# The last part of a fused attention and experts kernel: rows sorted by gather, output rows scattered, projection work between the last attention blocks

## The diff under test

Three things are changed.

1. The second item of projection weights (WO + 1) gets a place of its own, `late`, in room that the experts' weights take later. It is loaded in the ninth group of attention, and cut in eight pieces, four on ScalarE and four on VectorE, in groups 11 to 14.
2. The first projection step is split over its token tiles and put between the last three half groups of values.
3. `x` after attention is stored to a DRAM tensor. The sorting matrix multiplies two columns of names (token number, expert number); from the result GpSimd gathers the rows of `x` and of the bias in sorted order by indirect DMA and adds them. Expert steps add onto that, and each of four finished sorted tiles is scattered by indirect DMA to its rows of the output. The transposes of the choice and of `perm`, the bias matmuls, the 32 matmuls back and the last VectorE additions are gone.

```diff
 sp:
             for g in range(G):
+                if g == 9:
+                    sp.wait_ge(scored, 64)
+                    sp.dma_start(late, stream[WO + 1]).then_inc(ring_in[1], 16)
                 for u in range(8):
                     turn_p(g, g % 2, u)
+            sp.wait_ge(pv_done, 2 * G - 3)
+            load_item(WO + 2, 0)
             for u in range(4):
                 sp.wait_ge(p_landed[u], 16 * G)
-            load_item(WO + 1, 1)
-            sp.wait_ge(pv_done, 2 * G - 3)
-            load_item(WO + 2, 0)
...
             for t in range(T):
-                sp.wait_ge(result, t + 1)
-                sp.dma_start(out[t * P:(t + 1) * P, :], x_res[:, t, :]).then_inc(out_stored, 16)
-            sp.wait_ge(out_stored, 16 * T)
+                sp.wait_ge(xn_ready, 2 * T + t + 1)
+                sp.dma_start(x_rows[t * P:(t + 1) * P, :], x_res[:, t, :]).then_inc(x_stored, 16)
 pool:
-            pool.wait_ge(perm_ready, T)
-            nc.gpsimd.memset(ys, 0.0).then_inc(ys_zero, 1)
+            pool.wait_ge(x_stored, 16 * T)
+            pool.wait_ge(index_ready, 2)
+            for i in range(T):
+                nc.gpsimd.indirect_dma_start(ys[:, i * D:(i + 1) * D], None, x_rows,
+                                             bass.IndirectOffsetOnAxis(row_of[:, i:i + 1], 0)).then_inc(x_sorted[i], 16)
+                nc.gpsimd.indirect_dma_start(bias_s[:, i * D:(i + 1) * D], None, bias_in,
+                                             bass.IndirectOffsetOnAxis(expert_of[:, i:i + 1], 0)).then_inc(
+                                                 bias_sorted[i], 16)
+            for i in range(T):
+                rows = slice(i * D, (i + 1) * D)
+                pool.wait_ge(x_sorted[i], 16)
+                pool.wait_ge(bias_sorted[i], 16)
+                nc.gpsimd.tensor_tensor(ys[:, rows], ys[:, rows], bias_s[:, rows], ALU.add).then_inc(ys_ready, 1)
+            for i in range(T):
+                pool.wait_ge(e_added, EXPERTS + i)
+                nc.gpsimd.indirect_dma_start(out, bass.IndirectOffsetOnAxis(row_of[:, i:i + 1], 0),
+                                             ys[:, i * D:(i + 1) * D], None).then_inc(out_stored, 16)
+            pool.wait_ge(out_stored, 16 * T)
 act:
+            def late_hi_piece(p):
+                act.wait_ge(ring_in[1], 8 * WO)
+                nc.scalar.activation(chunks(late_hi)[:, p, :], chunks(late)[:, p, :], ACT.Copy,
+                                     scale=W_SCALE).then_inc(cut_hi, 1)
             for g in range(G):
                 for u in range(8):
                     attend(g, u)
+                    if 11 <= g < 11 + C and u == 3:
+                        late_hi_piece(g - 11)
...
-            o_cut(1, 1)
+            act.wait_ge(cut_lo, C * (WO + 2))
...
-            for t in range(T):
-                act.wait_ge(perm_turned, t + 1)
-                nc.scalar.activation(permT[:, t, :], bank[4 + t][:].bitcast(F16)[:, 0:512], ACT.Copy).then_inc(
-                    permT_ready, 1)
-            for t in range(T):
-                act.wait_ge(e_added, EXPERTS + t)
-                nc.scalar.activation(ys_hi[:, t, :], ys[:, t * D:(t + 1) * D], ACT.Copy).then_inc(ys_hi_cut, 1)
 dve:
+                    if 11 <= g < 11 + C and u == 6:
+                        late_lo_piece(g - 11)
...
+            nc.vector.tensor_copy(names[:, :, 0], sort_c[:, SC_PLACE:SC_PLACE + T])
+            nc.vector.tensor_copy(names[:, :, 1], first[:]).then_inc(named, 1)
             for t in range(T):
                 nc.vector.tensor_scalar(perm[:, t, :], iota, place[:, t:t + 1], None, ALU.is_equal).then_inc(
                     perm_ready, 1)
-            dve.wait_ge(choice_turned, 1)
-            nc.vector.tensor_copy(oneT, bank[2][0:EXPERTS, :].rearrange("e (t n) -> e t n", t=T)).then_inc(
-                choice_T, 1)
+            dve.wait_ge(indexed, 1)
+            of = bank[3][:, 0:2 * T].rearrange("p (t k) -> p t k", t=T)
+            nc.vector.tensor_copy(row_of, of[:, :, 0]).then_inc(index_ready, 1)
+            nc.vector.tensor_copy(expert_of, of[:, :, 1]).then_inc(index_ready, 1)
...
             for n in range(STEPS):
                 e = step_expert(n, mybir.EngineType.DVE)
                 rows = ys[:, bass.ds((n - e) * D, D)]
+                dve.wait_ge(ys_ready, min(n + 1, T))
                 dve.wait_ge(e_unit, n + 1)
                 wait(dve, e_added, n)
                 nc.vector.scalar_tensor_tensor(rows, bank[n % 4][:], step_mask[:, n:n + 1], rows, ALU.mult,
                                                ALU.add).then_inc(e_added, 1)
-                if n >= EXPERTS:
-                    ys_lo_part(n - EXPERTS)
-            ys_lo_part(T - 1)
-            for t in range(T):
-                dve.wait_ge(moe_out, t + 1)
-                nc.vector.tensor_tensor(x_res[:, t, :], bank[4 + t][:], x_res[:, t, :], ALU.add).then_inc(result, 1)
 pe:
-            for g, pair in ((G - 2, 1), (G - 1, 0), (G - 1, 1)):
-                spread_sums(g, pair)
-                for c in range(KT):
-                    values(g, g % 2, pair, c)
+            last_values(G - 2, 1)
             pe.wait_ge(masked, 8 * G)
-            o_step(0, 0, start=True)
+            o_step(0, 0, start=True, tiles=[0])
+            last_values(G - 1, 0)
+            o_step(0, 0, start=True, tiles=[1, 2])
+            last_values(G - 1, 1)
+            o_step(0, 0, start=True, tiles=[3])
             o_step(1, 1)
...
+                    if part is xn_hi and c == 0:
+                        pe.wait_ge(named, 1)
+                        for i in range(T):
+                            for t in range(T):
+                                mm = nc.tensor.matmul(bank[3][:, 2 * i:2 * i + 2], perm[:, t, i * P:(i + 1) * P],
+                                                      names[:, t, :], start=(t == 0), stop=(t == T - 1),
+                                                      skip_group_check=True)
+                        mm.then_inc(indexed, 1)
...
-            for i in range(T - 2):
-                pe.wait_ge(ys_lo_cut, i + 1)
-                for t in range(T):
-                    back(t, i)
-            pe.wait_ge(ys_lo_cut, T)
-            for t in range(T):
-                back(t, T - 2)
-                back(t, T - 1).then_inc(moe_out, 1)
```

More of the change, by code:

```diff
@@ L134, in kernel_program @@
         pT = [at(kib, 2 * KT * 512, F16).rearrange("p (x n) -> p x n", x=2 * KT) for kib in (88, 188, 196, 16)]
+        late = at(24, ITEM, F32)
+        late_hi, late_lo = at(40, ITEM, F16), at(44, ITEM, F16)
         we_hi = at(24, EXPERTS * ITEM, F16)
@@ L144, in kernel_program @@
         ys = at(132, T * D, F32)
-        ys_hi = at(140, T * D, F16).rearrange("p (t d) -> p t d", t=T)
-        ys_lo = at(144, T * D, F16).rearrange("p (t d) -> p t d", t=T)
+        bias_s = at(164, T * D, F32)
         perm = at(188, T * 512, F16).rearrange("p (t n) -> p t n", t=T)
-        permT = at(192, T * 512, F16).rearrange("p (t n) -> p t n", t=T)
-        ident_h = at(196, P, F16)
         before = at(197, P, BF16)
-        oneT = at(198, T * P, F16)[0:EXPERTS, :].rearrange("e (t n) -> e t n", t=T)
-        bias_f = at(200, D, F32)[0:EXPERTS, :]
-        bias_hl = [at(202, D, F16)[0:EXPERTS, :], at(203, D, F16)[0:EXPERTS, :]]
+        names = at(163, T * 2, F16).rearrange("p (t k) -> p t k", t=T)
+        row_of = at(198, T, I32)
+        expert_of = at(199, T, I32)
+        x_rows = nc.dram_tensor("x_rows", [B * S, D], F32).ap()
         def sb(name, shape, dtype):
@@ L209, in kernel_program @@
         mask_loaded = sem("mask_loaded")
-        bias_loaded = sem("bias_loaded")
+        x_stored = sem("x_stored")
+        x_sorted = [sem(f"x_sorted{i}") for i in range(T)]
+        bias_sorted = [sem(f"bias_sorted{i}") for i in range(T)]
+        named = sem("named")
+        indexed = sem("indexed")
+        index_ready = sem("index_ready")
         ring_in = [sem("ring_in0"), sem("ring_in1")]
@@ L284, in kernel_program @@
         chosen = sem("chosen")
-        choice_turned = sem("choice_turned")
-        choice_T = sem("choice_T")
         sort_loaded = sem("sort_loaded")
@@ L291, in kernel_program @@
         perm_ready = sem("perm_ready")
-        perm_turned = sem("perm_turned")
-        permT_ready = sem("permT_ready")
         sort_hi = sem("sort_hi")
@@ L298, in kernel_program @@
         steps_ready = sem("steps_ready")
[L299 to L303, removed]
+        ys_ready = sem("ys_ready")
         e_unit = sem("e_unit")
@@ L407, in _ @@
             for g in range(G):
+                if g == 9:
+                    sp.wait_ge(scored, 64)
+                    sp.dma_start(late, stream[WO + 1]).then_inc(ring_in[1], 16)
                 for u in range(8):
                     turn_p(g, g % 2, u)
+            sp.wait_ge(pv_done, 2 * G - 3)
+            load_item(WO + 2, 0)
             for u in range(4):
                 sp.wait_ge(p_landed[u], 16 * G)
-            load_item(WO + 1, 1)
```

(42 more changed lines are left out.)

## The computation

```python
x = x + matmul(fake_quant(layernorm(x)), fake_quant(ctx))                    # 1
x = x + gated_ffn(layernorm(x))                                              # 2, hidden 1376, 4-bit weights
n = layernorm(x)                                                             # 3, 32 heads of 128, 8 key/value heads
q, k, v = rmsnorm(n @ Wq.T), rmsnorm(ctx @ Wk.T), ctx @ Wv.T                 # 512 context rows per batch
x = x + (softmax(q @ k.T / sqrt(128) + mask) @ v) @ Wo.T
n = layernorm(x)                                                             # 4, 8 experts, one for each token
e = argmax(n @ gate_w.T + gate_b)
x = x + n @ expert_w[e].T + expert_b[e]
```

## Where the time went without the edit

| | before |
|---|---|
| time, median of 3 (lowest to highest) | 628.78 us (625.96 to 630.03) |
| profiled execution: its own time, span | 628.5 us, 626.5 us |
| PE, DVE, ACT, POOL busy, share of the span | 96%, 73%, 65%, 42% |
| chain that ended last | PE 71%, DVE 12%, ACT 9%, DMA 4% |
| one piece of a weight cut: ACT high half L521, DVE low half L816, mean | 615 ns, 743 ns |
| load of one 1 MB item, issue to landing, median | 5.1 us |
| SyncE's transposes L403 from 439.25 us on | 26 in 36.92 us |
| first sorting matmul; sorting; first expert matmul | 576.88 us; 8.08 us; 585.85 us |
| 132 expert matmuls, PE | 28.63 us |

### Its profile

How to read it: one execution, slowest core, us unless ns; L and a number is a source line. 1 busy time by engine, 2 the same in 40 slices (tenths; PEclk the granted TensorE clock), 3 DMA queues, 4 the chain that set the end, 5 groups by cost and what they waited for, 6 DMA issues and landing times.

```text
span 626.5 us, 10473 instructions
## 1 busy us (share of the span) xinstructions
PE 598.7 (96%) x3022; PEld 288.1 (46%) x3022; DVE 455.7 (73%) x1083; ACT 404.5 (65%) x1115; POOL 261.7 (42%) x203
## 2 busy tenths in 40 slices
PE   9999999999998999998899999999996999996997
PEld 7545444444443444443344455445452444444443
DVE  5898885666677678877899999999884635477433
ACT  4878245455564677778999999999991534433200
POOL 0490014244420246555988888888871000003000
PEclk9999999999999999999999999999998999997999
DMA  8921203344411289895999999999999555510001
GB/s 260 421 98 67 68 1 126 126 167 167 167 38 64 50 190 211 190 216 102 190 187 191 187 181 190 181 191 179 179 191 229 209 213 194 209 67 1 1 2 67
DMA packets 179612, 93.54 MB, mean 149 GB/s; under 512 B 170344, under 2 KB 170472, under 8 KB 175728
## 3 DMA queue, kind: packets, MB, share of 16 engines
q1 hardware_dynamic: 178992, 91.97, 60.3%
q10 hardware_dynamic: 576, 1.05, 0.5%
HBM read 50.00 MB, written 1.05 MB: 81 GB/s over the span
## 4 chain that ended last, share of the span: by engine, by line
PE 71%; DVE 12%; ACT 9%; DMA 4%; issue 3%; SPq 1%; POOL 0%; ACTq 0%; DVEq 0%
PE bank L1316 65%; ACT arena L743 3%; DMA arena<-arena 2%; DMA arena<-in_stream 2%; ACT arena L738 2%; PE bank L1535 2%; ACT bank L541 2%; PE bank L1637 1%; PE bank L1668 1%; DVE ln_st L820 1%; DVE arena L848 1%; DVE arena L816 1%; DVE arena L826 1%; DVE arena L968 1%; DVE arena L856 1%
## 5 line engine op out<-in xcount | busy, mean ns | idle before, releaser
L1316 PE MATMUL bank<-arena 128*128 128x512 f16 (+1 forms) x2448 | 542.8, 380 | 13.9 <-DMA arena<-arena 6.4
L1316 PEld LDWEIGHTS bank<-arena 128*128 128x128 f16 (+1 forms) x2448 | 237.5, 98 | 297.3 <-issue 15.0
L493 POOL TENSOR_TENSOR arena<-arena 128x512 f16<-128x512 f32 x128 | 148.5, 1161 | 30.8 <-ACT arena L738 25.2
L1161 DVE CUSTOM_DVE_ANT_0 arena<-bank,arena 128x512 f32<-128x512 f32 x128 | 87.9, 687 | 13.9 <-PE bank L1316 8.8
L816 DVE SCALAR_TENSOR_TENSOR arena<-arena 128x512 f16<-128x512 f32 (+1 forms) x104 | 71.7, 743 | 35.5 <-ACT arena L521 35.5
L743 ACT ACTIVATE arena<-arena,lift 128x512 f32<-128x512 f32 x128 | 91.5, 715 | 3.7 <-DVE lift L1164 1.7
L521 ACT ACTIVATE arena<-arena 128x512 f16<-128x512 f32 (+1 forms) x104 | 57.5, 615 | 42.0 <-PE bank L1316 35.4
L738 ACT ACTIVATE arena<-arena 128x512 f16<-128x512 f32 x128 | 78.6, 615 | 0.0
L483 POOL TENSOR_TENSOR arena<-arena 128x512 f16<-128x512 f32 x32 | 44.7, 1398 | 66.9 <-DVE arena L1080 66.9
L541 ACT ACTIVATE bank<-bank 128x128 f32<-128x128 f32 x192 | 50.4, 262 | 23.8 <-PE bank L1316 19.8
L506 POOL TENSOR_TENSOR arena<-arena 128x512 f16<-128x512 f32 x4 | 4.6, 1158 | 99.9 <-ACT arena L777 94.8
(11 more groups left out here) (150 smaller groups left out, 481.7 us busy)
## 6 DMA issues: line engine op xcount, KB each, us to landing
arena<-in_stream SPq DMA_DIRECT2D x28, 1024.0 KB, 5.1
arena<-in_ffn_scale SPq DMA_DIRECT2D x11, 768.0 KB, 4.9
arena<-in_ffn_int SPq DMA_DIRECT2D x11, 512.0 KB, 3.4
arena<-arena SPq DMA_TRANSPOSE x160, 3.4
arena<-in_nat SPq DMA_DIRECT2D x2, 1024.0 KB, 9.8
arena<-in_stream SPq DMA_DIRECT2D x4, 256.0 KB, 5.8
arena<-in_stream ACTq DMA_DIRECT2D x4, 256.0 KB, 5.9
arena<-in_x SPq DMA_DIRECT2D x1, 1024.0 KB, 8.7
```

Source lines behind the costliest of these rows:

```text
L493: nc.gpsimd.tensor_tensor(p_nat[u][:, S2:2 * S2], xn[:, (u + 2) % 4, :], p_nat[u][:, 0:S2], ALU.subtract).then_inc(p_lo, 1)
L1161: nc.vector.tensor_tensor_reduce(xn[:, (u + 2) % 4, :], bank[u % 4][:], mask[:, u % 2, :], -1.0, BIG, ALU.add, ALU.min, nmax[:, u % 4, 0:1 ...
L1316: mm = nc.tensor.matmul(out_ap, w, m, start=start and n == 0, stop=stop and n == 3 * len(pairs) - 1, skip_group_check=True)
```

## A guess before measuring

Attention was taken as full on TensorE (39.88 of 40 us) and ScalarE (39.34), the later projection as TensorE-bound. 1.8 + 0.7 - 5.0 - 1.5 - 7.2 = -11.2 took 628.8 to 617.6 us; predicted 617.5, range 612 to 624.

## On the chip

The edit saved 1.0% of the run time.

| | before | changed |
|---|---|---|
| time, median | 629.35 us (4 runs, 625.96 to 630.03) | 622.28 us (4 runs, 620.28 to 623.26) |
| ratio of the two | | 0.9897, 95% interval 0.9849 to 0.9945 |
| span of the profiled execution | 626.5 us | 618.5 us |
| PE, DVE, ACT, POOL busy, share of the span | 96%, 73%, 65%, 42% | 95%, 73%, 65%, 45% |

The kernel is 7.1 us faster in the medians and 8.0 us in the two profiled executions. The interval reaches some 3 us to either side, and the profiled execution of the changed kernel was the fastest of its four (spans of 618.5 to 621.5 us). So terms of one or two microseconds are read from the traces, stage by stage, and not from whole times.

A forecast was written before the change was run, and what follows sets the result against it.

The forecast's parts named there:

- the two large terms: End of attention: filled pauses minus 5.0 us, full clock minus 1.5; end of kernel after the last expert addition: minus 7.2.
- two small terms: Attention: plus 1.8 us for ScalarE pieces and 0.7 for the early load; around sorting: little moves, no charge.
- Faster by over 1%: Whole kernel: the outcome class given chance 0.83, against 0.12 for within 1% and 0.05 for slower by over 1%.
- attention up to its last three half groups: In attention: four ScalarE pieces cost 1.8 us, and the 1 MB load, its delay mostly absorbed, costs 0.7 us.
- pauses at attention's end filled, clock kept: End of attention: 36 projection matmuls fill TensorE's 5.1 us of idling, minus 5.0 us; clock stays full afterwards, minus 1.5.
- gate and sorting: Between projection and experts: the projection's gain survives to the gate and little moves around sorting; 0 us.
- last expert addition to the end: End of kernel: the addition is followed only by an indirect store, 4.8 us in place of 12.0, minus 7.2.
- around sorting little moves: At sorting: removed transposes stood beside a VectorE copy that the first expert step awaits anyway; no time charged.
- The strongest way to the other side: Gathers hold GpSimd 3 us each, stalling expert steps some 12 us; load stalls attention 4 us more: about 634 us.

## Review

### Why the prediction was right, and where it was wrong

The time had been predicted at 617.5 us, with 612 to 624 us as the range, from a sum of -11.2 us; measured were 622.28 us and, in the traces, -8.0 us. The direction and the two large terms were right, two small terms were wrong, both to the costly side, so that the time came out in the upper part of the range. "Faster by over 1%", to which I gave 0.83, came out by a hair and with luck: the ratio 0.9897 is 1.03% less, and its interval reaches from 0.55% to 1.5%.

| term | predicted | measured in the traces |
|---|---|---|
| attention up to its last three half groups | +2.5 | +4.3 |
| pauses at attention's end filled, clock kept | -6.5 | -7.3 |
| gate and sorting | 0 | +1.7 |
| last expert addition to the end | -7.2 | -6.7 |
| sum | -11.2 | -8.0 |

**The main cause of the gain is the end of the kernel.** Before, after the last expert addition came its cut into halves, 32 matmuls back to token order (7.0 us), a last addition and a store: 12.0 us. Now GpSimd issues one indirect store (0.97 us) and the span ends 5.2 us after the addition began. The step held, with 0.5 us too much hoped for: the indirect store, for which I had put 4 us without a row behind it, takes 4.5 us from the end of that addition to the end of the span. With this new tail alone, attention and projection left as they were, the span was 622.0 us, 4.5 us under the kernel before: 6.7 us less at the end and about 2 us more at sorting. Its median was 623.17 us, against 628.75 us for the kernel before in the same series.

**The second cause are the pauses at attention's end.** TensorE idled 1.21, 0.53 and 3.39 us there for VectorE and for the last DMA transposes. Projection tiles, whose operands are ready, now run in them, and the clock, which had stood at 0.83 in the ten microseconds after, stayed at 1.00. From the last three half groups to the first residual addition it took 91.7 us before and 84.4 us now. The step held, and was 0.8 us too small. But the 7.3 us are not from the tiles alone: without the early load of the second weight item the same stretch took 88.3 us, so 3.4 us come of the tiles, and 3.9 us of weights that are ready early, which attention has paid for (next paragraph). The net gain on this side is 3.0 us, and it rests on the traces: by whole times the kernel with the new tail alone has the same ratio, 0.9897, as the kernel with the whole change.

**Wrong: what delays attention, and by how much.** I had charged 1.8 us to the four ScalarE pieces, as that engine is busy 39.3 of 40 us, and 0.7 us to the early 1 MB load, saying that its delay should be absorbed before the values need the transposes. It is the reverse. In the changed kernel attention was already 4.7 us late when the first piece ran, and 4.3 us late at its end. With the load kept and the pieces moved behind attention, the load alone delayed attention by 3.6 us, leaving 0.6 us at most for the pieces. TensorE stood 3.0 us for a late transpose and went on at half clock. The row that should have warned me was the DMA share of attention, 1.04 before the change: I read from this that 1 MB finds no free place there. Cut into four loads of 256 KB one group apart, it made four pauses of 0.6 to 1.7 us and the same delay, 4.8 us. The Trainium skill ("Trainium Kernel Development and Optimization", section Key Constraints) says that DMAs issued from different engines' queues run on the same 16 DMA engines and interleave, so issuing from elsewhere saves only issue time. That bears on a load moved to another queue, which no run here tried: by that rule it would save SyncE the 0.58 us that it spends issuing the load, and not the bytes' time. So whether the full engines or the load's place in SyncE's queue ahead of the transposes makes the delay stays open.

What the early load buys was also tested. Without it, attention got 3.9 us back, but the projection's second step then waited 2.05 us for its weights, and half clock behind that pause cost 1.8 us more: the first tile of the projection was ready at 555.87 us with and without the early load. So that part of the change, load and pieces, is worth nothing beside the tiles, and the whole net gain on that side comes from the tiles between the values.

**Wrong: "around sorting little moves".** Step by step, for the instructions, this was right: the first expert step now waits for VectorE's last copy (0.86 us with its hand-over) where transposes of 0.89 us had stood. The step that failed is the tacit one, that work keeps its speed. From the first residual addition to the first expert matmul it took 26.9 us before and 28.6 us now. The chain up to the first sorting matmul, with two copies of names of 0.24 us in it, took 0.14 us more. The 16 matmuls that carry the names into sorted order took 0.40 us. The rest is the clock: the 32 sorting matmuls, the same as before, took 9.24 us in place of 8.08 us. Four transposes taken out of the pause ahead of sorting had kept TensorE busy until 0.3 us before sorting; now it idles 1.33 us there. Before, the clock came back from 0.5 about 2.1 us after sorting began, now after 4.8 us, and every microsecond at half clock does half a microsecond's work: (4.8 - 2.1) / 2 = 1.35 us, which is the 1.16 us of the sorting matmuls and half of the 0.40 us. With six matmuls of no use put into the two pauses ahead of sorting, the clock came back after 1.1 us, the same 32 matmuls took 7.64 us, and the way from the first sorting matmul to the first expert matmul fell from 10.5 to 8.9 us. That shows that the clock sets this cost. That the removed transposes in particular had kept the clock's low stretch short is not shown. This stretch lasted 6.8 us before and 10.2 us in the changed kernel; with the transposes alone put back it was 10.2 us again, in a single execution, and with the six matmuls 6.8 us. On the other side, with the new tail alone it was 10.2 us too, where up to the first residual addition the kernel is the one before. So either the new work between gate and sorting as a whole lengthened it, or its 6.8 us before are chance of one execution; that stays open. Five executions of the same sorting code took 10.51 to 11.27 us from the first sorting matmul to the first expert matmul. The Trainium skill ("TensorE: Matmul & The Clock Gate", Part 1) has half rate as the default state of the array and activity as what releases it, and says that the number of slow matmuls differs between runs of one kernel; the trace agrees in both, with 1.1 us against 4.8 us, and with 4.8 to 6.3 us for the same code.

**The strongest way to the other side** was eight gathers that hold GpSimd for 3 us each and a load that stalls attention by 4 us more than the 0.7 us charged. The first didn't happen (about 1 us each, and TensorE waited for none of them); the second did for the most part (3.6 to 4.3 us in all), and should have had a larger share of the sum.

### What to carry to other kernels

Where a profile shows a DMA share near 1, charge a load moved into that stretch at nearly its full length, and do not hope to save by cutting it up: here an item that takes 5.1 us from issue to landing cost 4.3 us whole and 4.8 us in four parts. Then ask what it saves later; here cost and saving cancelled at 3.9 us. When matmuls or transposes are removed just ahead of dense work, look at the granted clock there, as the removed work may have been keeping it up. Filling a pause with independent work that has to be done anyway can gain both the pause and the clock. Judge changes of this size by mile posts in the trace (the same instruction in both kernels), since the whole times here could not tell three of these kernels from the changed one or from each other.

### What the runs showed of the hardware

- Six TensorE matmuls that nobody needs made the kernel no slower: span 616.6 us against 618.5 us, of which 1.6 us lie between the first sorting matmul and the first expert matmul, where the clock returned after 1.1 us instead of 4.8 us.
- In the same sorting code the clock returned 4.8 us after its start in one execution and 6.3 us in another (10.51 and 11.27 us to the first expert matmul), so a single execution can't settle a difference under 1 us there.
- A pause of 3.03 us for a late transpose was followed by matmuls at half clock (six in 2.72 us); pauses of 0.6 to 1.7 us in the same loop were not (six in 1.46 us). Behind attention a pause of 2.05 us was followed by a clock of 0.57, from about 1 us after its end.
- An indirect DMA of 128 rows of 2 KB held GpSimd 0.94 to 1.19 us. From issue to landing the median was 2.7 us for the scatters, 3.7 us for the gathers of `x` and 4.1 us for those of the bias.
